# Unread TensorE products at the start of a language model's tower, and a weight fold in three additions

### What is the reference?

```python
logits = b
for k in range(order):                      # order 4, 1024 columns
    logits = logits + Wt[k][x[..., k]]
...
h = _L0_tok_ref(x, L0_tok_W, L0_tok_b)
h = h + _L0_attn_ref(_layernorm(h, axis=-1), ...)
# in it, with Win of 128 x 1024:
h = jnp.einsum('blv,dv->bld', x, Win) + bin
...
h = h + _L0_ffn_ref(_layernorm(h, axis=-1), ...)
```

### What does the change do?

Nine products of the constant `minus_ones` with itself, into an idle PSUM bank that nobody reads, stand first in TensorE's list; four more stand between the norm weights and the contexts. The fold of the projection weights, one reduction over a strided view, becomes three additions that halve the blocks (8 to 4, 4 to 2, 2 to 1), each waiting for the one before.

```diff
-        win_folded = sb("win_folded", [P, C])
+        win_folds = sb("win_folds", [P, KV // 2, C])
...
             def win_total():
 
-                pe.wait_ge(s("folded"), 1)
-                t_.matmul(psum[:, BANK_SUMS, 0:C], minus_ones[:, :], win_folded[:, :], start=True, stop=True)\
+                pe.wait_ge(s("folded"), 3)
+                t_.matmul(psum[:, BANK_SUMS, 0:C], minus_ones[:, :], win_folds[:, 0, :], start=True, stop=True)\
                     .then_inc(s("win_summed"), 1)
...
+            def keep_warm_early(n):
+
+                for _ in range(n):
+                    t_.matmul(psum[:, BANK_IDLE, 0:P], minus_ones[:, :], minus_ones[:, :], start=True, stop=True,
+                              skip_group_check=True)
...
+            pe.wait_ge(s("consts_ready"), 1)
+            keep_warm_early(9)
             tok_float_bias(0)
...
+            keep_warm_early(4)
             context(0, 0)
             context(0, 1)
             context(0, 2, stop=True)
...
             def fold_win():
                 dve.wait_ge(s("loaded_win"), 32)
-                v.tensor_reduce(win_folded[:, :], win[:, :, :].rearrange("p k c -> p c k"), mybir.AxisListType.X,
-                                ALU.add).then_inc(s("folded"), 1)
+                src, n = win, KV // 2
+                for step in range(3):
+                    if step:
+                        dve.wait_ge(s("folded"), step)
+                    tt(win_folds[:, 0:n, :], src[:, 0:n, :], src[:, n:2 * n, :], ALU.add).then_inc(s("folded"), 1)
+                    src, n = win_folds, n // 2
```

### What does the profiler show before the change?

One profiled execution on the slowest core, in us unless ns is written; L12 is line 12 of the kernel. 1 busy time (PEld: TensorE's weight loads), 2 busy tenths in 40 slices (PEclk: granted clock), 3 DMA queues, 4 the chain that ended last, 5 costly groups with the idle time before them and its releaser, 6 DMA issues.

```text
span 108.6 us, 1517 instructions; the slowest of 8 cores (106.8 to 108.6 us)
## 1 busy us (share of the span) xinstructions
PE 87.5 (81%) x496; PEld 58.8 (54%) x496; DVE 83.8 (77%) x295; ACT 37.3 (34%) x79; POOL 31.4 (29%) x51
## 2 busy tenths in 40 slices
PE   0099999989798988898989898999887859838730
PEld 0037845745595767786868686867534325313300
DVE  5789996989987568657867696725899997999490
ACT  1455400501400304031312223112845999652300
POOL 4670633221024238423241514212206000000800
PEclk9999999999999999999999999999999999997699
DMA  3479999868999997899999900000000000000045
GB/s 33 125 187 256 311 313 278 288 174 201 223 104 261 350 318 235 139 151 184 175 166 175 166 12 0 6 0 0 0 0 0 0 0 0 0 0 9 12 181 193
DMA packets 5770, 14.20 MB, mean 131 GB/s; under 512 B 1537, under 2 KB 1793, under 8 KB 5378
## 3 DMA queue, kind: packets, MB, share of 16 engines
q0 software_dynamic: 1584, 7.34, 31.0%
q1 hardware_dynamic: 3888, 6.72, 22.1%
q10 hardware_dynamic: 290, 0.04, 0.5%
HBM read 16.17 MB, written 1.05 MB: 158 GB/s over the span
## 4 chain that ended last, share of the span: by engine, by line
PE 41%; DVE 35%; ACT 10%; issue 4%; DMA 3%; POOL 3%; ACTq 1%; DVEq 1%
PE psum L535 6%; PE psum L489 5%; PE psum L730 5%; PE psum L553 4%; PE psum L642 4%; PE psum L694 4%; DVE ur L950 4%; PE psum L482 3%; DVE st_row L903 3%; DMA tok_row<-in_rows 3%; DVE mv L908 3%; POOL rs L265 3%; DVE ui L953 2%; DVE amax L1098 2%; DVE rdiag L919 2%
## 5 line engine op out<-in xcount | busy, mean ns | idle before, releaser
L265 POOL TENSOR_TENSOR rs<-mv,half_exp 128x1 f32<-128x1 f32 x22 | 13.2, 609 | 36.9 <-DVE mv L908 36.9
L535 PE MATMUL psum<-rdiag,n 128*128 128x128 f32 x36 | 8.5, 323 | 3.5 <-DVE rdiag L919 3.2
L589 PE MATMUL psum<-w,hid 128*128 128x128 f32 x64 | 10.2, 287 | 0.0
L256 POOL DMA_INDIRECT part<-in_tok_table,tok_rows x8 | 7.8, 974 | 7.8 <-DMA part<-in_tok_table,tok_rows 5.2
L489 PE MATMUL psum<-part,ident 128*128 128x512 f32 x20 | 9.5, 614 | 0.0
L343 ACT COPY z<-psum 128x128 f32<-128x128 f32 x8 | 2.1, 265 | 21.0 <-PE psum L535 21.0
L576 PE MATMUL psum<-z,w 128*128 128x128 f32 x64 | 9.0, 284 | 0.4 <-ACT z L343 0.4
L535 PEld LDWEIGHTS psum<-rdiag,n 128*128 128x128 f32 x36 | 5.3, 188 | 7.4 <-DVE rdiag L919 7.4
L589 PEld LDWEIGHTS psum<-w,hid 128*128 128x128 f32 x64 | 8.2, 191 | 1.4 <-ACT hid L348 1.4
L576 PEld LDWEIGHTS psum<-z,w 128*128 128x128 f32 x64 | 7.8, 191 | 1.2 <-ACT z L343 0.5
L903 DVE BATCH_NORM_STATS2 st_row<-psum 128x6 f32<-128x128 f32 x16 | 4.7, 296 | 4.7 <-PE psum L589 2.6
(11 more groups left out here) (161 smaller groups left out, 196.9 us busy)
## 6 DMA issues: line engine op xcount, KB each, us to landing
w<-in_w SPq DMA_DIRECT2D x8, 256.0 KB, 5.6
wg<-in_wg POOLq DMA_DIRECT2D x1, 1024.0 KB, 9.8
wu<-in_wu POOLq DMA_DIRECT2D x1, 1024.0 KB, 16.5
wd<-in_wd POOLq DMA_DIRECT2D x1, 1024.0 KB, 21.3
out<-part SPq DMA_DIRECT2D x4, 256.0 KB, 2.1
win<-in_win SPq DMA_DIRECT2D x1, 512.0 KB
wout<-in_wout SPq DMA_DIRECT2D x1, 512.0 KB, 12.6
inv_g<-in_inv_gate SPq DMA_DIRECT2D x1, 512.0 KB, 11.3
```

What stands on the lines that cost most here:

```text
L256: g.indirect_dma_start(part[t][k][:, :], None, d["tok_table"].rearrange("k r v -> (k r) v"), bass.IndirectOffsetOnAxis(ap=tok_rows[:, t * ...
L265: g.tensor_tensor(rs[:, t, :], mv[:, t, 1:2], half_exp[:, 0:1], ALU.pow).then_inc(s("ln_rstd", t), 1)
L535: return t_.matmul(psum[:, bank, 0:P], src[:, t, :], rdiag[:, t, :], start=False, stop=True, skip_group_check=True)
L589: last = t_.matmul(residual(t), hid[:, t, k * P:(k + 1) * P], w2[:, l, k, :], start=False, stop=(l == LAYERS - 1 and k == KF - 1), skip_gr ...
```

### What were the times without the change?

| | before |
|---|---|
| time, median of 3 runs | 110.8 us (110.76 to 111.85) |
| time of the profiled execution | 110.71 us |
| its span, slowest core | 108.6 us (cores 106.8 to 108.6) |
| TensorE matmul busy | 87.5 us, 81% |
| VectorE busy | 83.8 us, 77% |
| ScalarE, GpSimd busy | 37.3 us, 31.4 us |
| granted TensorE clock, mean by core | 0.982 to 1.000 |

### What did the forecast say?

Until 19 us the order of the start bounds the kernel. Savings of 1.9 and 2.0 us less 1.0 net 2.9; floors leave the sum 1.0 to 1.3 us earlier, giving 109.6 us (range 108.9 to 110.8).

### What happened to the run time?

The kernel now needs 0.64% more time.

The changed kernel takes 111.96 us (median of 20 runs, 110.42 to 113.65), the kernel before 110.75 us (20 runs in turn with them): 1.1% slower by the medians. The ratio is 1.0064, 95% interval 1.0036 to 1.0091.

What follows compares the result with a forecast made beforehand.

Steps and rivals of the forecast that it cites:

- If TensorE is at full rate from there: Start of kernel: early products fill the idle time before 5.27 us, so bias row and norm weights then run at full rate.
- The rival: Ahead of the contexts: early products don't raise the rate, 8 passes delay contexts 1.0 to 1.9 us, about 112 us; chance 0.08.
- That TensorE ran at half rate ahead of the contexts: Start of kernel: 512-column passes cost 0.94 us in the bias row against 0.46 in the contexts.
- the saving on the bias row: Float bias rows on TensorE at the start: full rate saves 1.9 us.
- The norm weights: Turned norm weights on TensorE, between bias row and contexts: full rate saves 2.0 us.
- the four products behind them: Late unread products ahead of the contexts: their 8 passes cost 1.0 us.
- The 1.0 to 1.3 us: VectorE's first embedding sum: starts this much earlier than 17.94 us, after the floors limit the net 2.9 us.
- the 5.27 us ahead of its bias row: TensorE's start: idle time before 5.27 us, to take 18 early passes of about 0.23 us, 4.1 us in all.
- The floor of 16.65 us: VectorE ahead of the first embedding sum: free at about 16.65 us, without 0.95 us of waiting and with the shorter fold.
- The additions: VectorE's fold: three additions of 0.73, 0.42 and under 0.42 us replace a reduction of 1.90 us.
- That the chain keeps the gain to the end: Behind the first embedding sum: the chain computes throughout and should keep the 1.0 to 1.3 us to the end.

### Why was the prediction wrong?

The prediction was 109.6 us, a gain of 1.1%; measured were 111.96 us, a loss of 1.1% by the medians (0.6% by the ratio).

**The main cause.** The early products raise TensorE's clock in time on most cores, not on all. In two traces of the changed kernel 12 of 16 cores had the raised clock in the bias row. On 11 of these the embedding sum started at 16.31 to 17.50 us; one had a late gather (20.15 us). On the other 4 the clock rose only after the norm weights, the four products ahead of the contexts were mostly delay, and the sum started at 18.39 to 18.73 us (17.61 to 17.70 on such cores with these four left out). A late core that also falls to half rate in the down projection is a slow one (eight passes in 3.57 us in place of 1.90 on a core of 110.0 us; 1.90 on another late core of 108.5 us): from the start of the sum to the end the cores took 89.8 to 90.3 us without this fall and 91.0 to 91.4 with it. The time is that of the slowest of eight cores, and 15 of 20 runs have one of 109.3 us or more. Shown by taking the fall away: with nine more unread products in TensorE's waits at the end, the changed kernel took 110.73 us beside 110.92 us before, and 1 core span of 80 was that long, not 34 of 160 (10 of 248 before). The late products alone, without the early ones, took 112.3 us, with 31 such spans of 80.

**The step that failed:** "If TensorE is at full rate from there". It was an if, and the sum went on as though it held on every core. It fails twice. On 4 of 16 cores the rate did not come in time: bias and norm weights took 3.75 to 3.78 us each, as before. And on all 12 cores where it came it went away again, with a granted clock of 0.50 to 0.64 between 8 and 10 us, although TensorE was busy. Before the fall stood the bias row, passes on one row of the array, and some of the norm weights. The bias row does not always bring it: with the same start and more products at the end of the kernel, 3 of 5 raised cores kept the clock, all of them cores on which it rose only at the bias row. With a constant on 128 rows in its place (the bias itself left out) no core's clock fell before 16 us, the sums started at 16.35 to 16.77 us on all eight, and the kernel took 110.22 us, 0.7% faster than before.

The Trainium skill, "TensorE: Matmul & The Clock Gate", Part 1, says that the default state is throttled, that activity releases it, and that the number of products that run slow differs from run to run. Here it differs from core to core: in one execution the 18 passes of the nine early products took 3.72 us on one core and 4.21 us on another.

**The rival** (early products that don't raise the rate, the contexts 1.0 to 1.9 us later, about 112 us) named what happens on a quarter of the cores, and got too small a chance (0.08 for slower by over 1%). That its time was met is in part luck: the late cores that kept full rate at the end took 108.4 to 108.6 us, no more than the slowest core before, and a run of about 112 us took the fall at the end as well, which the rival did not have, or a late gather.

That TensorE ran at half rate ahead of the contexts was read rightly, and so was the saving on the bias row where the rate came: 1.98 us in place of 3.75. The norm weights saved 0.3 to 1.3 us on those cores, not 2.0, as the clock fell in them, and the four products behind them took 1.1 to 1.9 us, not 1.0; the waits for the gathers and VectorE hid most of the difference.

**The size of the gain.** The 1.0 to 1.3 us were taken from one core, on which the sum started at 17.94 us before. That was one of the three slowest; over the eight cores of the same trace it started at 16.87 to 18.42 us, median 17.43. Nor were the 5.27 us ahead of its bias row idle on every core: the bias row began at 3.47 to 5.27 us before, and on the four late cores behind the early products at 5.19 to 5.48. The floor of 16.65 us was about right: the 11 cores' median is 16.80. So even there the gain is 0.6 us, and the median core span improved by 0.2 us.

**The additions** were priced about right (a fold of 1.46 us in place of 1.90, against some 1.57 forecast); put in alone, without any product, they change nothing: 110.85 us against 110.81.

**That the chain keeps the gain to the end** held in the middle and failed at the end, where the prediction saw only computing: on some cores TensorE's waits there let the clock fall, which costs 1.2 us.

**Without the late products** (the early ones and the additions kept) the kernel took 111.72 us, not the 110.5 to 111.0 first expected: of five cores with a raised clock in its trace three made the contexts in 6.4 to 7.5 us in place of 5.3 to 5.8, one of them after a wait of 2.5 us for the gathers. So the four late products help on some cores where the early ones work, and harm where they don't. The long spans of that kernel are in no trace; that the lost clock explains them is not shown.

**Open.** The kernel before also has a core that starts late (18.42 us) and four that fall to half rate at the end, but seldom both on one: only 10 spans of 248 reach 109.3 us. In the traces 5 of 16 cores start the sum at 18.39 us or later with the change and 1 of 8 before; whether a late start also makes the fall more likely no run shows. Why the clock rises in time on one core and not on another is open too.

### What carries over to other kernels?

With several cores, predict the slowest one: ask on which share of cores a clock rises, and what the others pay for the products that were to raise it. Unread products belong where the engine waits in every case; in front of work that may itself be late, they are paid in full. After such a change look at all cores' spans, and at how the times of single runs group, before reading the trace of one.

### What did the runs show of the hardware?

- Behind passes on one row a raised clock fell while TensorE was busy without a gap: 0.51 from 8 to 11 us on core 0 of the changed kernel. Six cores of two other traces, on which it had risen only at these passes, kept it (norm weights in 2.05 us). With a constant on 128 rows it was 1.00 in every stretch of two us between 4 and 16 us, and the norm weights took 1.95 us, on all eight cores, also on two on which it had risen earlier (early passes in 3.66 and 3.91 us). Rows and data changed together.
- The granted clock reads 1.00 at the start although passes of 512 columns take 0.94 us there (3.75 us for four) and 0.46 later: the rate at the start has to be read from the durations.
- TensorE's waits of 1.48 and 0.57 us with 0.38 us of work between them stood before the fall to 0.50 in the down projection, on some cores and not on others with the same waits; filling them with products kept 1.00 on all eight traced cores.
- In the trace with only the late products, the two cores on which these eight passes ran almost wholly at half rate (1.81 and 1.92 us, the others 1.06 to 1.13) are the two that fell at the end. Of the four late cores of the changed kernel, the one whose eight passes took longest (1.43 us, the others 1.06 to 1.17) is the one that fell. Where a core's clock rises and where it falls seem to be tied.
